# Pair products of two samples at a time, an eleventh one-hot table, and the layers of the tower in PSUM banks of their own

**Profile.** One profiled execution on the slowest core, in us unless ns is written; L12 is line 12 of the kernel. 1 busy time (PEld: TensorE's weight loads), 2 busy tenths in 40 slices (PEclk: granted clock), 3 DMA queues, 4 the chain that ended last, 5 costly groups with the idle time before them and its releaser, 6 DMA issues.

```text
span 119.0 us, 3469 instructions
## 1 busy us (share of the span) xinstructions
PE 100.0 (84%) x1460; PEld 89.4 (75%) x1460; DVE 65.8 (55%) x187; ACT 71.4 (60%) x151; POOL 72.2 (61%) x68
## 2 busy tenths in 40 slices
PE   0039999999999989969759999998997796993892
PEld 0027888888888768859749999987996794992890
DVE  5057999999999999701561763121066221076111
ACT  4069977999955999994573544235367216354111
POOL 0777777878877787867777777677776600000000
PEclk9999999999999999999999999999999999999999
DMA  2796969997999511036212112121121200000000
GB/s 51 202 413 216 337 187 273 332 299 207 220 209 370 201 44 44 22 77 121 61 45 72 50 52 62 45 65 45 50 70 45 59 15 0 6 6 0 0 0 1
DMA packets 6128, 13.61 MB, mean 114 GB/s; under 512 B 1882, under 2 KB 2434, under 8 KB 6093
## 3 DMA queue, kind: packets, MB, share of 16 engines
q1 hardware_dynamic: 3776, 8.98, 24.2%
q0 software_dynamic: 2048, 4.20, 12.5%
q10 hardware_dynamic: 288, 0.22, 0.9%
HBM read 13.39 MB, written 0.00 MB: 112 GB/s over the span
## 4 chain that ended last, share of the span: by engine, by line
PE 47%; DVE 17%; DMA 13%; ACT 12%; issue 8%; SPq 2%; ACTq 0%
PE gram L354 23%; PE gram L368 13%; DVE onehot L585 9%; DMA ids_bc<-ids_onehot_dram 7%; PE layer L381 6%; DVE table_lo L590 6%; DMA table_raw<-tbl_dram 6%; PE turned L337 3%; ACT onehot L476 3%; ACT feats L486 2%; ACT distance L469 2%; DVE z L619 2%; ACT z L501 2%; PE layer L390 2%; ACT feats L493 1%
## 5 line engine op out<-in xcount | busy, mean ns | idle before, releaser
L297 POOL DMA_INDIRECT rows<-tbl_dram,ids_sb x64 | 72.0, 1125 | 22.0 <-issue 19.2
L323 PE MATMUL gram<-onehot,table_hi 128*128 128x512 f32 x82 | 34.2, 417 | 7.8 <-ACT table_hi L449 7.8
L327 PE MATMUL gram<-onehot,table_lo 128*128 128x512 f32 x82 | 33.5, 409 | 0.0
L619 DVE COPY_PREDICATED z<-mask_sb,gram 27x128 f32<-27x128 int32 (+1 forms) x64 | 17.8, 278 | 25.6 <-ACT z L501 24.4
L354 PE MATMUL gram<-feats 128*27 128x27 f32 x1024 | 28.0, 188 | 4.4 <-issue 3.5
L354 PEld LDWEIGHTS gram<-feats 128*27 128x27 f32 x1024 | 27.6, 105 | 5.4 <-issue 5.4
L585 DVE TENSOR_SCALAR onehot<-ids_bc,const_sb 128x512 fp32r<-128x512 int16 x64 | 29.1, 482 | 4.4 <-DMA ids_bc<-ids_onehot_dram 4.4
L501 ACT ACTIVATE z<-gram 27x128 f32<-27x128 f32 (+1 forms) x64 | 16.3, 255 | 15.8 <-PE gram L354 14.1
L323 PEld LDWEIGHTS gram<-onehot,table_hi 128*128 128x128 f32 x82 | 16.3, 199 | 11.4 <-issue 7.8
L327 PEld LDWEIGHTS gram<-onehot,table_lo 128*128 128x128 f32 x82 | 16.4, 200 | 3.4 <-DVE table_lo L590 0.2
L368 PE MATMUL gram<-z,w 128*128 128x128 f32 x128 | 15.2, 277 | 3.7 <-DVE z L619 3.7
(11 more groups left out here) (18 smaller groups left out, 30.8 us busy)
## 6 DMA issues: line engine op xcount, KB each, us to landing
table_raw<-tbl_dram SPq DMA_DIRECT2D x8, 512.0 KB, 3.8
ids_bc<-ids_onehot_dram SPq DMA_DIRECT2D x3, 384.0 KB, 4.4
rows<-tbl_dram,ids_sb POOLq DMA_INDIRECT x64, 3.3
w<-w_first_dram SPq DMA_DIRECT2D x4, 256.0 KB
table_raw<-tbl_dram SPq DMA_DIRECT2D x1, 640.0 KB, 5.6
table_raw<-tbl_dram SPq DMA_DIRECT2D x2, 256.0 KB, 5.9
w_sb<-w_dram SPq DMA_DIRECT2D x1, 512.0 KB, 6.0
dense_sb<-dense_t_dram SPq DMA_DIRECT2D x1, 256.0 KB, 4.2
```

Source lines behind the costliest of these rows:

```text
L297: pool.indirect_dma_start(rows[:, t, n, :], None, tables[f], bass.IndirectOffsetOnAxis(ap=ids_sb[:, t, n:n + 1], axis=0),).then_inc(rows_l ...
L323: pe.matmul(gram[:, bank, :], table_hi[:, b, c, :], onehot[:, place, :], start=(c == 0), stop=False)
L327: pe.matmul(gram[:, bank, :], table_lo[:, b, c, :], onehot[:, place, :], start=False, stop=(c == CHUNKS[i] - 1)).then_inc(chunk_used, 1)
L619: last = dve.copy_predicated(z_view(t, q, j), mask, column_view(t, q, j, 0))
```

**Starting point.**

| what | value |
|---|---|
| time, 3 runs | median 122.84 us (121.44 to 123.24) |
| the profiled execution | 121.16 us, its span 119.0 us |
| granted TensorE clock | 1.00 in all stretches |
| busy over the span | PE 84%, DVE 55%, ACT 60%, POOL 61% |
| 5 to 15 us, busy of 10 | PE 7.18, DVE 7.05, ACT 7.90, DMA share 0.85 |
| 15 to 25 us, busy of 10 | PE 10.00, DVE 10.00, ACT 8.48, DMA share 0.82 |
| 25 to 35 us, busy of 10 | PE 10.00, DVE 10.00, ACT 9.22, DMA share 0.91 |
| 35 to 45 us, busy of 10 | PE 9.48, DVE 9.98, ACT 8.01, DMA share 0.60 |
| pair products (L354) | first at 52.8 us, last at 107.8 us |
| ACT in the chain of waits just before them | 48.49 to 52.73 us without a break |
| GpSimd gathers | 64, end between 90 and 95 us |

**Computes.**

```python
e = stack([tbl_f[ids[:, f]] for f in range(26)], axis=1)          # 512 x 26 x 128
combined = concatenate([r_dense_output[:, None, :], e], axis=1)   # 512 x 27 x 128
interactions = einsum('bfd,bgd->bfg', combined, combined)         # 27 x 27 per sample
flat = interactions[:, iu, ju]                                    # 351 pairs above the diagonal
h = concatenate([r_dense_output, flat, r_dense_output], axis=1)   # 512 x 607
h = maximum(h @ W_top1 + b_top1, 0)                               # 512
h = maximum(h @ W_top2 + b_top2, 0)                               # 256
y = h @ W_top3                                                    # 1
```

**Change tried.**

- One matmul takes two samples: weights 128x64 (two samples at a pitch of 32 columns in `feats`, the five spare columns set to zero once by DVE), moving operand 2x27 columns. Of the 64x54 result the two diagonal blocks are used. The ids and dense vectors are fed in an order of samples that fits this.
- A tile is two strips of 64 PSUM rows, one after the other, each over all four banks. Every tile uses the same four banks, so a strip waits until DVE has merged the same strip of the tile before. `z` is filled with the same 16 ACT copies and 16 DVE merges a tile, released by a whole strip (64 samples) where it was a unit of 32.
- The three layers write into two banks of their own. Column blocks 2 and 3 of layer 1 wait for the ReLU of blocks 0 and 1; layer 1 of a tile waits for the copied output of the tile before; layer 2 goes by output block.
- An eleventh table (1250 rows, 10 chunks, 8 of them made on DVE) is multiplied; 15 are gathered. The dense vectors are transposed on TensorE with the gathered rows; the 512-column copy of them on ACT is gone. The gathered rows have two tile buffers where there were four.
- Raw tables have four buffers where they had three. The first table comes in three pieces (2, 2 and 4 chunks), the ids of tables 1 to 3 before table 2, the identity matrix by itself later.

```diff
-ONEHOT = SMALL + MEDIUM[:1]
+ONEHOT = SMALL + MEDIUM[:2]
-ACT_CHUNKS = [2, 2, 1, 2, 2, 1, 2, 2, 1, 3]
+ACT_CHUNKS = [2, 2, 1, 2, 2, 1, 2, 2, 1, 3, 2]
-BUFFERS = 3
+RAW_BUFFERS = 4
+HI_BUFFERS = 3
+LO_BUFFERS = 3
+FIRST_PIECES = [(0, 2), (2, 4), (4, 8)]
-IDS_GROUPS = [(0, 1), (1, 4), (4, 7), (7, 10)]
+IDS_GROUPS = [(0, 1), (1, 4), (4, 8), (8, 11)]
...
+ROW_TILES = 2
+DENSE = -1
+TURNED = [DENSE] + GATHERED
+GROUPS = [TURNED[i:i + 4] for i in range(0, len(TURNED), 4)]
+PITCH = 32
+TWO = 2 * SLOTS
+PER_BANK = 8
+PER_STRIP = 4 * PER_BANK
...
-        layer2 = [psum(f"layer2_{i}", [P, 512]) for i in range(2)]
+        layer = [psum(f"layer_{i}", [P, 4, P]) for i in range(2)]
...
             load_table(1)
+            load_ids(1)
             load_table(2)
-            load_ids(1)
+            sp.dma_start(identity[:, :], eye).then_inc(identity_loaded, 16)
             load_table(3)
             load_ids(2)
+            sp.dma_start(dense_sb[:, :, :], dense_natural).then_inc(dense_loaded, 16)
             load_table(4)
             load_ids(3)
             load_table(5)
-            sp.dma_start(dense_sb[:, :], dense_t).then_inc(dense_loaded, 16)
+            load_table(6)
             load_w1(0)
...
                 for g, group in enumerate(GROUPS):
+                    if t >= ROW_TILES:
+                        pool.wait_ge(turned_full, (t - ROW_TILES) * len(GROUPS) + g + 1)
...
-            def pairs(t, units):
-                pe.wait_ge(dense_copied, 1)
+            def pairs(t, strip):
                 pe.wait_ge(turned_read, (t + 1) * len(GROUPS))
-                if t < 2:
-                    pe.wait_ge(product_copied, K // 2)
+                if t == 0:
+                    pe.wait_ge(gaps_set, 1)
+                    pe.wait_ge(product_copied, (K + 1) // 2)
                 else:
-                    pe.wait_ge(h1_act, (t - 1) * NT_1 // 2)
-                    pe.wait_ge(h1_dve, (t - 1) * NT_1 // 2)
-                for j in units:
-                    for i in range(UNIT_SAMPLES):
-                        k, column = divmod(i, PER_BANK)
-                        sample = UNIT_SAMPLES * j + i
-                        vectors = feats[:, (t * P + sample) * SLOTS:(t * P + sample + 1) * SLOTS]
-                        last = pe.matmul(
-                            gram[STRIP * j:STRIP * j + SLOTS, 2 * (t % 2) + k,
-                                 column * SLOTS:(column + 1) * SLOTS],
-                            vectors, vectors, start=True, stop=True)
-                        if i == UNIT_SAMPLES - 1:
-                            last.then_inc(gram_unit, 1)
+                    pe.wait_ge(z_merged, 4 * (t - 1) + 2 * strip + 2)
+                for i in range(PER_STRIP):
+                    k, column = divmod(i, PER_BANK)
+                    position = t * P + 64 * strip + 2 * i
+                    two = feats[:, position * PITCH:(position + 2) * PITCH]
+                    last = pe.matmul(
+                        gram[64 * strip:64 * (strip + 1), k, column * TWO:(column + 1) * TWO],
+                        two, two.rearrange("p (a f) -> p a f", f=PITCH)[:, :, 0:SLOTS],
+                        start=True, stop=True)
+                last.then_inc(gram_strip, 1)

-            def first_layer(t, ns=range(NT_1)):
-                pe.wait_ge(z_merged, (t + 1) * UNITS)
+            def first_layer(t):
+                pe.wait_ge(z_merged, 4 * (t + 1))
                 if t == 0:
...
+                else:
+                    pe.wait_ge(y_copied, t)
+                for n in range(NT_1):
+                    if n >= 2:
+                        pe.wait_ge((h1_act, h1_dve)[n % 2], t * (NT_1 // 2) + 1)
...
-                for n in ns:
-                    pe.wait_ge((h1_act, h1_dve)[n % 2], t * (NT_1 // 2) + n // 2 + 1)
-                    for m in range(NT_2):
+                for m in range(NT_2):
+                    pe.wait_ge(h1_act, (t + 1) * (NT_1 // 2))
+                    for n in range(NT_1):
+                        if n == NT_1 - 1:
+                            pe.wait_ge(h1_dve, (t + 1) * (NT_1 // 2))
...
# order of calls on TensorE
             product(8)
+            transposes(1, [1])
             product(9)
-            transposes(1, [1, 2])
-            pairs(0, [0, 1])
-            pairs(0, [2, 3])
+            product(10)
+            transposes(1, [2])
+            pairs(0, 0)
+            pairs(0, 1)
             transposes(1, [3])
-            pairs(1, [0, 1])
-            pairs(1, [2, 3])
+            pairs(1, 0)
+            pairs(1, 1)
+            transposes(2, [0])
             first_layer(0)
-            transposes(2, [0, 1])
+            transposes(2, [1])
             second_layer(0)
+            transposes(2, [2])
+            third_layer(0)
             first_layer(1)
-            third_layer(0)
-            transposes(2, [2])
+            transposes(2, [3])
             second_layer(1)
-            transposes(2, [3])
-            pairs(2, [0, 1])
+            pairs(2, 0)
             third_layer(1)
-            pairs(2, [2, 3])
+            pairs(2, 1)
...
# order of calls on ScalarE
             copy_products(6)
             copy_turned(1, [0])
-            copy_dense()
+            make_onehot(10)
+            copy_turned(1, [1])
             copy_products(8)
-            copy_turned(1, [1, 2])
+            copy_products(10)
+            copy_turned(1, [2])
             act.wait_ge(params_loaded, 16)
             act.wait_ge(w1_summed, W1_PIECES)
-            copy_columns(0)
+            copy_columns(0, 0)
             copy_turned(1, [3])
-            copy_columns(1)
-            relu_1(0)
-            copy_turned(2, [0, 1])
+            copy_columns(0, 1)
+            copy_columns(1, 0)
+            copy_turned(2, [0])
+            copy_columns(1, 1)
+            relu_1(0, 0)
+            relu_1(0, 2)
...
# VectorE
             dve.memset(warm_up[:, :], 0.0).then_inc(warm_up_set, 1)
+            dve.memset(slots(0, BATCH, SLOTS, PITCH - SLOTS), 0.0).then_inc(gaps_set, 1)
             dve.memset(w1_more, 0.0).then_inc(w1_more_cleared, 1)
```

More of the change, by code:

```diff
@@ L93, in feature_of_slot, with sample_of_position @@
 def feature_of_slot():
-    return [0] + [1 + f for f in ONEHOT] + [1 + f for f in GATHERED]
+    return [1 + f for f in ONEHOT + TURNED]
+def sample_of_position():
+    p = np.arange(P)
+    return p // 64 * 64 + p % 2 * 32 + p % 64 // 2
 def dense_places():
@@ L136, in tower @@
         ids_sb = sb("ids_sb", [P, TILES, len(GATHERED)], I32)
[L137 to L140, removed]
+        rows = sb("rows", [P, ROW_TILES, len(GATHERED), D])
+        dense_sb = sb("dense_sb", [P, TILES, D])
+        table_raw = sb("table_raw", [P, RAW_BUFFERS, MOST, D])
+        table_lo = sb("table_lo", [P, LO_BUFFERS, MOST, D], F32R)
+        table_hi = sb("table_hi", [P, HI_BUFFERS, MOST, D], F32R)
         ids_bc = sb("ids_bc", [P, K, BATCH], I16)
@@ L213, in slots, with column_view, layer1_out, layer2_out @@
         def slots(first_sample, samples, first, count):
[L215 to L221, removed]
+            of_samples = feats[:, first_sample * PITCH:(first_sample + samples) * PITCH]
+            return of_samples.rearrange("p (s f) -> p s f", f=PITCH)[:, :, first:first + count]
+        def column_view(q, j, first_col):
+            cols = gram[STRIP * j:STRIP * j + SLOTS, :, 0:PER_BANK * TWO]
+            cols = cols.rearrange("p k (s a c) -> p a c k s", a=2, c=SLOTS)[:, j % 2]
             last = first_col + q + 4 * (BLOCKS_OF_STRIP[q] - 1)
-            return cols.rearrange("p k (s c) -> p c k s", c=SLOTS)[:, first_col + q:last + 1:4]
+            return cols[:, first_col + q:last + 1:4]
         def z_view(t, q, j):
[L227 to L232, removed]
+            dst = z[STRIP * q:STRIP * q + SLOTS, t, 0:BLOCKS_OF_STRIP[q], PER_STRIP * j:PER_STRIP * (j + 1)]
+            return dst.rearrange("p c (k s) -> p c k s", k=4)
+        def layer1_out(n):
+            return layer[n % 2][:, n // 2, :]
+        def layer2_out(m):
+            return layer[m][:, 2, :]
+        layer3_out = layer[0][0:1, 3, :]
         block = ctx.enter_context(nc.Block())
@@ L238, in _ @@
             sp.dma_start(ids_sb[:, :, :], ids_gathered).then_inc(ids_loaded, 16)
-            for half in range(2):
-                part = slice(half * CHUNKS[0] // 2, (half + 1) * CHUNKS[0] // 2)
-                sp.dma_start(table_raw[:, 0, part, :], small_tables[0][:, part, :]).then_inc(first_half_loaded[half], 16)
+            for n, (first, end) in enumerate(FIRST_PIECES):
+                sp.dma_start(table_raw[:, 0, first:end, :], small_tables[0][:, first:end, :]
+                             ).then_inc(first_piece_loaded[n], 16)
             def load_table(i):
[L246 to L249, removed]
+                if i >= RAW_BUFFERS:
+                    sp.wait_ge(lo_done, FIRST_LO[i - RAW_BUFFERS + 1])
+                sp.dma_start(table_raw[:, i % RAW_BUFFERS, 0:CHUNKS[i], :], small_tables[i]
```

(64 more changed lines are left out.)

157 lines of the change are left out of this document (78 added, 79 removed).

**Forecast.** It took VectorE to bound the kernel up to the first pair product at 52.8 us, TensorE behind it. Terms summed to +0.7 us on 122.84; as more start idle may go, it set 122.2 us, 8 in 10 between 118.3 and 126.0.

**Outcome.** Run time went up by 7.1%.

The changed kernel took 133.91 us (median of 10 runs, 130.65 to 145.56), the kernel before 122.83 us beside it. Taken over the runs within 1.5% of each kernel's fastest, which are three of the changed kernel's ten and eight of the other's, the ratio is 1.0713, with a 95% interval of 1.0617 to 1.081: slower by about 7%, where the ratio of the medians is 1.09. The profiled execution took 132.4 us and its span is 130.6 us, 11.6 us longer than before.

A forecast was written before the change was run, and what follows sets the result against it.

The forecast's parts named there:

- The tail of a strip: Behind the last pairs of tiles 2 and 3: eight ScalarE copies and four merges take 3.2 us against 2.36 waited, +1.6 us.
- TensorE pays by moved columns: Pair products: moved columns stay the same, so 128 records of 54 columns at some 48 ns; four tiles give -2.8 us.
- -0.6 for a gap: Between the pair products of tiles 0 and 1: about 0.6 us of the 1.30 us gap goes.
- Pair products of tile 2: Priced like every tile's pairs: 6.95 us before, some 6.2 us as 128 two-sample records.
- The eleventh table, +4.7: VectorE's stretch before the pairs: eight more compares and five subtractions, at most 5.9 us, taken as +4.7 for partial overlap.
- the earlier start, -2.0: Start of the kernel: ids come earlier, saving 2.0 us of the 4.4 us VectorE lost waiting for them.
- the shorter queue, -1.5: ScalarE ahead of the pairs: the 1.14 us dense copy goes and the last product copy is of one bank, -1.5 us.
- Layer 1 of tile 0 and its neighbours, +1.6, +0.5, -0.8: Blocks 2 and 3 wait behind tile 1's copies, merges; tile 1's layer 1 for copied output; layer 2 covers tile 2's gap.
- the strongest slower way: Start gains nothing (transfers at 0.85 share), a pair record costs twice 27 ns, full +5.9 shows: +6.7, for 129.5 us.

**Why the prediction was wrong.**

I forecast 122.2 us and no measurable change; the kernel became about 7% slower.

The main cause is in what stands between a tile's pair products and its first layer. The changed kernel hands the products to ScalarE and VectorE by 64 samples where it was 32, so TensorE waits 3.5 us behind the last pairs where it waited 2.36; and behind that wait it comes back at a lower clock, so that layer 1 of tiles 2 and 3 takes 5.4 us instead of 3.84. In the profiled executions the waits are 2.3 us and the slow layers 3.2 us of the 11.6 us by which the span grew; 2.3 us more is a later start of the pairs, 2.1 us the stretch between tile 1's and tile 2's pairs, and 1.8 us the pair products of tiles 2 and 3. Both parts of the main cause are shown: with spare products in the wait, and nothing else changed, layer 1 took 3.84 us at a granted clock of 1.00 and the part behind the first pairs fell by 3.1 us; with release by 32 samples the waits fell by 1.17 and 1.18 us. The Trainium skill, "TensorE: Matmul & The Clock Gate", Part 1, says that "the default state is throttled, and activity releases the throttle"; the trace agrees, with 0.69 and 0.70 after the waits and 1.00 after the same time filled with products.

The 3.2 us belong to these two executions. The kernel before was profiled in one at a granted clock of 1.00 throughout; in 8 of 15 others it averaged 0.971 to 0.986, and its times of 121.1 to 121.8 us became 122.2 us or more. The changed kernel never was above 0.987. So in typical times both kernels lose something to the clock, and the changed one loses more; how much more can't be told from these figures to better than a fall or two of 1.6 us each.

Two steps of the prediction failed, the price of a pair record and the layer behind the wait. Its terms came to +0.7 us, and its forecast lay 1.3 us below that; the span grew by 11.6 us. Point by point:

- **The tail of a strip, "tiles 2 and 3 both show it: +1.6".** The mechanism was right and its own size nearly so (+1.17 us a tile where I took 0.8), but I priced the wait alone and took the layer behind it at its old speed, so the clock stood at nothing where it cost 3.2 us. The trace before had the warning only as an absence: behind its first product TensorE was never idle for more than 2.36 us. The clock is a price on top of a wait, here larger than the wait's growth.
- **"TensorE pays by moved columns", 48 ns a record, -2.8 us, and -0.6 for a gap.** Wrong, and the largest miss in the sum: with -3.4 us booked, the stretches with pair products grew by 1.6 us (-0.24, +1.30 and +0.54), 5.0 us apart. (By its own numbers the term was 4 x (6.95 - 6.2) = 3.0 us.) A record of 64 columns of weights and 54 moved took 58.2 ns, and cutting the weights to 59 brought 54.2. These lie within 1 ns of the line from 27 ns (27 columns each) to 112 ns (128 each, start to start at full clock), read at the wider operand; the four records of layer 3, with one column of weights and 128 moved, start 108 ns apart, so there the moved columns set the cost. My two rows had equal widths on both sides, so they couldn't tell weights from moved columns. It cost 0.5 us a tile where I had booked a gain of 0.7. In tiles 0 and 1 it was made up by gaps that went: that stage fell by 0.24 us. With one sample to a matmul again and all else as changed, the part behind the first pair was shorter by some 1.5 us besides one fall of the clock fewer.
- **Pair products of tile 2.** The forecast took them to gain 0.7 us. They took 8.28 us with layer 3 of the tile before between the strips, 6.98 before: +1.3. Some 0.5 is the records, and 0.5 is layer 3's four records, which lay among the pair records before and took almost no time of their own, and now take 0.53 us. All of it comes with the two-sample form: with one sample to a matmul, and strips and banks as changed, the same stretch took 6.92 us. How the remaining 0.3 us arises is open.
- **The eleventh table, +4.7, the earlier start, -2.0, the shorter queue, -1.5.** The table alone put off the pairs by 4.98 us. The start gave 1.27 us; the wait between the last product and the first pair fell from 1.77 to 1.20 us, so the queue gave 0.6 and not 1.5, the rest having been hidden behind TensorE. Another 0.6 came from the first products, which start 0.43 us apart until that falls to 0.23: 13 before, 10 after. Together the pairs began 2.3 us later where I said 1.2.
- **Layer 1 of tile 0 and its neighbours, +1.6, +0.5, -0.8.** +1.3 said, +2.08 measured between the end of tile 1's pairs and the start of tile 2's. The stall for the first ReLU was there (1.6 us), and one for the second behind it. I put it down to the place of the ReLU behind the copies; the larger part is that the copies themselves stood behind a copy that waits for transposes done only after the pairs. With that one call moved, the layer took 4.66 us for 5.99: 1.3 us went.
- **The range.** 118.3 to 126.0 us held no term for the clock, and a pair record at twice its old 27 ns only in the strongest slower way, which came to 129.5 us. That way isn't what happened: the start did gain 1.3 us, and its number is nearer to the measured one only by luck.

Left open: how the timed ratio splits among the parts. With one-sample products and release by 32 samples it was 1.04, with the eleventh table alone 1.03, so most of what remains there is the table; but single falls of the clock, 1.6 us each, come and go between executions of one kernel. Left open too is the spread of the changed kernel: four of its ten times are 137.7 to 145.56 us, where the highest of the kernel before is 128.0, and no trace of them was kept. The one profiled execution of that length, 139.88 us with one call moved on ScalarE, lost 6.36 us to late gathered rows; whether the others did isn't shown.

**What to carry to other kernels.**

Before making a hand-over coarser, look at what the waiting engine does next: where TensorE is the one that waits, price the wait and then the work behind it at the lower clock. When matmuls are merged, count the columns of the weights and of the moved operand separately, and cost a float32 record like these by the wider. When calls are reordered on a helper engine, check that nothing which can only be ready after the critical stage stands ahead of what that stage hands over.

**What was not expected of the hardware.**

The clock did not fall at one length of wait. Idle time of TensorE right before layer 1, and the time of that layer, in six profiled executions:

| kernel | tile 2: idle, layer 1 (us) | tile 3: idle, layer 1 (us) |
|---|---|---|
| before | 1.35, 3.84 | 2.36, 3.84 |
| before, eleventh table alone | 1.21, 3.84 | 2.36, 5.46 |
| one sample, release by 32 | 1.35, 3.84 | 2.36, 5.47 |
| one sample, release by 64 | 2.52, 3.84 | 3.54, 5.47 |
| changed | 2.52, 5.47 | 3.54, 5.37 |
| changed, 59 columns of weights | 2.52, 5.47 | 3.54, 5.47 |

In tile 2 eight transposes (1.0 us) lie ahead of the idle time, in tile 3 nothing. Behind 1.21 and 1.35 us it never fell, behind 2.36 and 2.52 us in four of six, behind 3.54 us always. With the one call moved on ScalarE it fell behind both waits (2.51 us, then layer 1 in 5.21 us; 3.54 us, then 6.79 us). Within layer 1 of tile 0, behind a stall of 1.58 or 1.59 us, it fell in one of five, with 59 columns of weights.

A gather can hold GpSimd for many times its usual length while VectorE is busy. GpSimd's timeline of the changed kernel:

```profile
44.87 1.64 POOL L322 DMA_INDIRECT rows<-tbl_dram,ids_sb  x1 [0.30 <-issue]
46.82 7.25 POOL L322 DMA_INDIRECT rows<-tbl_dram,ids_sb  x1 [0.30 <-issue]
54.37 0.94 POOL L322 DMA_INDIRECT rows<-tbl_dram,ids_sb  x1 [0.30 <-issue]
```

VectorE's timeline of the same kernel, the end of its unbroken work:

```profile
50.73 2.51 DVE L647 TENSOR_TENSOR w<-w,z 128x512 f32<-128x512 f32 x4
```

The gather of 7.25 us ends at 54.07 us, 0.83 us after VectorE fell silent at 53.24; gathers behind that take 0.94 us each. Most others during VectorE's work took 1.1 to 1.6 us, so not every gather is held while VectorE works. In the kernel before it was 2.80 us, ending 0.82 us after VectorE's last such sum (49.89 to 50.71), and in the run with the moved call 11.70 us, again 0.82 us after (53.35 to 54.17); there the late rows held TensorE for 6.36 us. All eight profiled executions have such a gather, of 2.50 to 11.70 us, and each ends 0.82 or 0.83 us after VectorE's last sum. The Trainium skill, "SBUF — State Buffer", section "SBUF: two separate sides", states that while VectorE runs an operation in a 2-port performance mode, GpSimd is locked out of the port pair that the two share and "cannot write the descriptors" of a transfer. For `tensor_tensor`, which these last sums are, that section of the Trainium skill gives no such mode, only a contention with GpSimd's reads. The times here agree that a gather can wait for VectorE; which of VectorE's operations holds it isn't shown, since no run here took VectorE's work away.
